# V for all key heads projected once and read back from HBM, and x loaded in four parts

**Profile.** The page is one execution under the profiler, slowest core; times in us unless marked ns, Lnnn a source line. Parts: engine busy times, 40 slices in busy tenths (PEclk is TensorE's granted clock), DMA queues, the critical chain, the costliest instruction groups (busy, mean ns, idle before and its releaser), DMA issues. The chain is left out here.

```text
span 3495.6 us, 50282 instructions
## 1 busy us (share of the span) xinstructions
PE 2935.5 (84%) x16336; PEld 2314.2 (66%) x16336; DVE 2162.8 (62%) x3738; ACT 1594.0 (46%) x3214; POOL 1406.9 (40%) x1294
## 2 busy tenths in 40 slices
PE   5899998998999539951589999999999638888998
PEld 4676676676776438951478888888887524555787
DVE  5655556556556336645589999999999671222232
ACT  2444434444434124412377777777777322222221
POOL 2645645556455120021056666666666421111000
PEclk8999999999999769985799999999999868888999
DMA  1000000000000133311233233233332300000000
GB/s 74 1 1 1 16 1 2 16 1 1 7 1 1 69 110 120 123 53 52 63 106 119 96 119 120 94 119 117 106 115 95 100 6 6 7 6 0 1 0 24
DMA packets 122608, 180.64 MB, mean 52 GB/s; under 512 B 11108, under 2 KB 95076, under 8 KB 119528
## 3 DMA queue, kind: packets, MB, share of 16 engines
q1 hardware_dynamic: 119272, 168.99, 14.5%
q0 software_dynamic: 3072, 8.39, 0.8%
HBM read 155.33 MB, written 22.02 MB: 51 GB/s over the span
## 5 line engine op out<-in xcount | busy, mean ns | idle before, releaser
L653 POOL TENSOR_TENSOR attn_probs<-attn_probs,attn_rinv 128x1024 f32<-128x1024 f32 (+6 forms) x256 | 355.7, 1396 | 349.4 <-DVE attn_rinv L503 340.1
L581 ACT ACTIVATE attn_probs<-attn_score,attn_nmax 128x1024 f32<-128x1024 f32 (+6 forms) x256 | 213.7, 835 | 238.5 <-DVE attn_nmax L498 236.3
L388 PE MATMUL attn_bank<-attn_pT,attn_V 128*128 128x512 f32 (+3 forms) x832 | 320.2, 537 | 0.9 <-ACT attn_pT L458 0.9
L645 POOL TENSOR_TENSOR attn_rs<-attn_raw,attn_rope 64x512 f32<-64x512 f32 x160 | 238.7, 1492 | 199.1 <-ACT attn_raw L558 192.8
L407 PE MATMUL attn_score<-attn_kT,attn_qT 128*128 128x512 f32 (+3 forms) x1248 | 311.7, 379 | 5.8 <-ACT attn_probs L581 5.8
L1727 ACT ACTIVATE ssm_decay<-ssm_decay,ssm_tab 128x128 f32<-128x128 f32 x1024 | 312.3, 393 | 0.0
L417 PE MATMUL attn_tbank<-main_ident,attn_probs 128*128 128x128 f32 x1376 | 204.9, 282 | 75.2 <-DVE attn_pT L456 59.1
L388 PEld LDWEIGHTS attn_bank<-attn_pT,attn_V 128*128 128x128 f32 x832 | 160.5, 197 | 152.3 <-issue 132.1
L1644 PE MATMUL ssm_ybank<-ssm_wout,ssm_yg 128*128 128x256 f32 x1024 | 245.4, 383 | 3.1 <-issue 3.0
L407 PEld LDWEIGHTS attn_score<-attn_kT,attn_qT 128*128 128x128 f32 x1248 | 219.4, 193 | 42.3 <-issue 5.8
L1599 PE MATMUL ssm_gbank<-mamba_xT,ssm_wg 128*128 128x256 f32 x1536 | 234.6, 301 | 7.6 <-DVE ssm_gate L1801 7.6
(11 more groups left out here) (275 smaller groups left out, 6466.5 us busy)
## 6 DMA issues: line engine op xcount, KB each, us to landing
ssm_decay<-sums_rows SPq DMA_DIRECT2D x128, 512.0 KB, 3.7
ssm_eacb<-decay_rows SPq DMA_DIRECT2D x224, 128.0 KB, 3.0
ffn_w_in<-moe_w_dram SPq DMA_DIRECT2D x16, 1024.0 KB, 6.2
moe_in<-disp_zeros SPq DMA_DIRECT2D x4, 1280.0 KB, 8.5
ffn_rows<-moe_in SPq DMA_DIRECT2D x8, 640.0 KB, 7.1
moe_out<-ffn_result SPq DMA_DIRECT2D x8, 640.0 KB, 6.5
ssm_wx_in<-ssm_wx_dram SPq DMA_DIRECT2D x8, 512.0 KB, 5.4
ssm_wg_in<-ssm_wg_dram SPq DMA_DIRECT2D x8, 512.0 KB, 4.6
```

Source lines behind the costliest of these rows:

```text
L388: last = nc.tensor.matmul(out[:, q0:], V[b][:, j, :], pT[c][:, j, q0:], start=(j == 0), stop=(j == nb - 1))
L581: nc.scalar.activation(probs[u % NP][:, 0:keys_of(i)], score[u % 2][:, 0:keys_of(i)], ACT.Exp, bias=nmax[:, u % NP:u % NP + 1], scale=1.0, ...
L645: nc.gpsimd.tensor_tensor(rs[i][lo:lo + DH // 2, :], raw[i][half, :], rope[half, table, c * BANK:(c + 1) * BANK], ALU.mult).then_inc(sin_d ...
L653: nc.gpsimd.tensor_tensor(row, row, rinv[:, u % NP:u % NP + 1].broadcast_to([P, keys_of(i)]), ALU.mult)\
```

**Timings so far.**

| what | value |
|---|---|
| median of 3 runs | 3487.86 us (3487.6 to 3495.66) |
| the profiled execution, and its span | 3497.35 us, 3495.6 us |
| TensorE busy in the span | 2935.5 us (84%) |
| VectorE, ScalarE, GpSimd busy | 2162.8, 1594.0, 1406.9 us |
| mean granted TensorE clock | 0.914 |
| first normalization on VectorE | from 9.58 to 31.24 us |
| in it: statistics, their sums, normalized rows, one rest of 512 columns | 5.32, 1.15, 5.26, 0.69 us |
| first weights rounded (ScalarE) and split (VectorE) | 1.48, 1.76 us |
| first score of attention | at 63.58 us |
| two halves of a rotation on GpSimd at a boundary of rounds | 3.02 us |
| V projection products (128 columns each) | 384, from 53.4 to 1014.4 us |

**Reference program.**

```python
x = x + attention(layernorm(x))

def attention(x):                       # B, S, D = 2, 1024, 256
    q = (x @ Wq.T).reshape(b, s, 16, 128)
    k = (x @ Wk.T).reshape(b, s, 4, 128)
    v = (x @ Wv.T).reshape(b, s, 4, 128)
    q = q * cos + rotate_half(q) * sin
    k = k * cos + rotate_half(k) * sin
    k, v = repeat(k, 4, axis=2), repeat(v, 4, axis=2)
    scores = einsum('bhqd,bhkd->bhqk', q, k) * 128 ** -0.5
    scores = where(iq >= ik - 128, scores, -inf)
    out = einsum('bhqk,bhkd->bhqd', softmax(scores), v)
    return out.reshape(b, s, 2048) @ Wo.T
```

**Modification.** The loading stage and the first normalization become one stage that works on x in four parts, and it also loads the first weights, the tables and the mask. The V items leave the list of the rounds. Ahead of the first score, 16 products of a tile of 128 tokens with Wv of all four key heads (512 columns) are made, copied to SBUF, written to HBM, and read back per key head and batch into the tiles that the V items filled. The weights of a round have 640 columns instead of 768.

```diff
+def attention_front_stage(nc, x_dram, x_sb, ident_dram, ident, xT, constants):
...
+    NQ4 = NT // 4
...
+            @block.sync
+            def _(sp):
+                rows = x_dram.rearrange("(i p) d -> p i d", p=P)
+                for q in range(NQ4):
+                    sp.dma_start(x_sb[:, 4 * q:4 * q + 4, :], rows[:, 4 * q:4 * q + 4, :]).then_inc(x_in[q], 16)
+                    if q == 0:
+                        sp.dma_start(ident[:, :], ident_dram).then_inc(ident_in, 16)
+                for dst, src in constants:
+                    sp.dma_start(dst, src).then_inc(constants_in, 16)
+                sp.wait_ge(constants_in, 16 * len(constants))
+
+            @block.vector
+            def _(dve):
+                v = nc.vector
+
+                def statistics(q):
+                    dve.wait_ge(x_in[q], 16)
+                    for i in range(4 * q, 4 * q + 4):
+                        v.bn_stats(stats[:, i, :], x_sb[:, i, :]).then_inc(stats_done, 1)
+                    for i in range(4 * q, 4 * q + 4):
+                        dve.wait_ge(stats_done, i + 1)
+                        v.bn_aggr(mv[:, i, :], stats[:, i, :]).then_inc(aggr_done, 1)
+                    dve.wait_ge(aggr_done, 4 * q + 4)
+                    v.tensor_scalar(rstd[:, 4 * q:4 * q + 4], mv[:, 4 * q:4 * q + 4, 1], LN_EPS, None, ALU.add).then_inc(var_done, 1)
+
+                def normalize(q):
+                    dve.wait_ge(sqrt_done, q + 1)
+                    v.reciprocal(rstd[:, 4 * q:4 * q + 4], std[:, 4 * q:4 * q + 4]).then_inc(rstd_done, 1)
+                    dve.wait_ge(rstd_done, q + 1)
+                    for i in range(4 * q, 4 * q + 4):
+                        v.tensor_scalar(xn[:, i, :], x_sb[:, i, :], mv[:, i, 0:1], rstd[:, i:i + 1],
+                                        ALU.subtract, ALU.mult).then_inc(rows_ready, 1)
+
+                def rest(t):
+                    dve.wait_ge(copied, t + 1)
+                    v.tensor_tensor(columns(t, xT[1]), banked(t), columns(t, xT[0]), ALU.subtract).then_inc(split, 1)
+
+                statistics(0)
+                for q in range(NQ4):
+                    if q + 1 < NQ4:
+                        statistics(q + 1)
+                    normalize(q)
+                    if q:
+                        rest(2 * q - 2)
+                        rest(2 * q - 1)
+                rest(2 * NQ4 - 2)
+                rest(2 * NQ4 - 1)
+
+            @block.tensor
+            def _(pe):
+                pe.wait_ge(ident_in, 16)
+                for t in range(NT // 2):
+                    pe.wait_ge(rows_ready, 2 * t + 2)
+                    if t >= 4:
+                        pe.wait_ge(split, t - 3)
+                    for j in range(2):
+                        for k in range(DK):
+                            last = nc.tensor.transpose(bank[t % 4][:, (j * DK + k) * P:(j * DK + k + 1) * P],
+                                                       xn[:, 2 * t + j, k * P:(k + 1) * P], ident[:, :])
+                    last.then_inc(transposed, 1)
+
+            @block.scalar
+            def _(act):
+                def root(q):
+                    act.wait_ge(var_done, q + 1)
+                    nc.scalar.activation(std[:, 4 * q:4 * q + 4], rstd[:, 4 * q:4 * q + 4], ACT.Sqrt).then_inc(sqrt_done, 1)
+
+                def copy(t):
+                    act.wait_ge(transposed, t + 1)
+                    nc.scalar.activation(columns(t, xT[0]), banked(t), ACT.Copy).then_inc(copied, 1)
+
+                root(0)
+                for q in range(NQ4):
+                    if q + 1 < NQ4:
+                        root(q + 1)
+                    copy(2 * q)
+                    copy(2 * q + 1)
...
-    first_items = [(kind, 1, 0, c) for kind in "kqv" for c in range(NG)]
+    first_items = [(kind, 1, 0, c) for kind in "kq" for c in range(NG)]
...
+        wv = [kT[1][i][:, :].rearrange("p (k n) -> p k n", k=DK) for i in range(2)]
+        values = oT[:, :, :].rearrange("p h (j d) -> p (h j) d", d=KVH * DH)
...
+                def load_qk(g):
+                    sp.dma_start(w_in[:, :, :], wqk_d[bass.ds(g, 1), :, :, :].rearrange("a p k n -> (a p) k n"))\
+                        .then_inc(qk_in, 16)
...
-                load_qkv(0)
-                sp.dma_start(rope[:, :, :], rope_d).then_inc(consts_in, 16)
-                sp.dma_start(mask[:, :], mask_d).then_inc(consts_in, 16)
-                load_wo(0)
+                def load_values(g, b):
+                    sp.dma_start(V[b][:, :, :], values_d[b, bass.ds(g, 1), :, :, :].rearrange("a p j d -> (a p) j d"))\
+                        .then_inc(v_in[b], 16)
+
+                for b in range(B):
+                    for half in range(2):
+                        first, end = half * 4, half * 4 + 4
+                        sp.wait_ge(tile_copied, b * QT + end)
+                        for g in range(KVH):
+                            sp.dma_start(values_d[b, g, :, first:end, :],
+                                         values[:, first:end, g * DH:(g + 1) * DH]).then_inc(values_out[half], 16)
+                    for half in range(2):
+                        sp.wait_ge(values_out[half], (b + 1) * 16 * KVH)
+                    load_values(0, b)
                 with sp.Fori(1, KVH) as g:
                     sp.wait_ge(w_split, g * B)
-                    load_qkv(g)
+                    load_qk(g)
+                    sp.wait_ge(item_done, place(g * B - 1, last_items[0]) + 1)
+                    load_values(g, 0)
+                    sp.wait_ge(item_done, place(g * B, last_items[0]) + 1)
+                    load_values(g, 1)
...
-                    elif kind == "v":
-                        wait(pe, v_copied, owner * NV + c + 1)
                     elif kind == "o":
                         wait(pe, o_copied, owner * NO + h * NG + c + 1)
                     else:
@@ -360,7 +463,7 @@
                     b = b if d == 0 else 1 - b
                     out = bank[parity(it, x)]
                     bank_free(it, x)
-                    if kind in "kqv" and d:
+                    if kind in "kq" and d:
                         pe.wait_ge(w_split, owner - b + B)
                     if kind in "kq":
                         n0 = (HG if kind == "k" else h) * DH
@@ -369,19 +472,11 @@
                                  for k in range(DK) for wp, xp in split_products((w, xT))]
                         for n, (wp, xp) in enumerate(pairs):
                             last = nc.tensor.matmul(out[:, :], wp, xp, start=(n == 0), stop=(n == len(pairs) - 1))
-                    elif kind == "v":
-                        for j in range(GT):
-                            t0 = b * S + (c * GT + j) * P
-                            pairs = [(xp[:, k, t0:t0 + P], wp[:, k, (HG + 1) * DH:])
-                                     for k in range(DK) for xp, wp in split_products((xT, w))]
-                            for n, (xp, wp) in enumerate(pairs):
-                                last = nc.tensor.matmul(out[:, j * DH:(j + 1) * DH], xp, wp,
-                                                        start=(n == 0), stop=(n == len(pairs) - 1))
...
-                        wait(pe, v_copied, owner * NV + NV)
+                        wait(pe, v_in[b], (owner - b) * (16 // B) + 16)
...
+                def value_tile(n):
+                    pe.wait_ge(wv_split, 1)
+                    wait(pe, tile_copied, n - 1)
+                    pairs = [(xp[:, k, n * P:(n + 1) * P], wp[:, k, :]) for k in range(DK) for xp, wp in split_products((xT, wv))]
+                    for m, (xp, wp) in enumerate(pairs):
+                        last = nc.tensor.matmul(score[1][:, n % 2 * BANK:(n % 2 + 1) * BANK], xp, wp,
+                                                start=(m == 0), stop=(m == len(pairs) - 1))
+                    last.then_inc(tile_done, 1)
+
+                for m, x in enumerate(first_items):
                     item(-1, 1, x)
-                pe.wait_ge(consts_in, 32)
+                    for n in range(4 * m, 4 * m + 4):
+                        value_tile(n)
                 scores(0, 0, 0)
+                pe.wait_ge(tile_copied, NT)
...
+                nc.vector.tensor_tensor(wv[1], wv_in[:, :, :], wv[0], ALU.subtract).then_inc(wv_split, 1)
...
-                def copy_values(it, b, x):
-                    c = x[3]
-                    wait(act, item_done, place(it, x) + 1)
-                    nc.scalar.activation(V[1 - b][:, c * GT:(c + 1) * GT, :],
-                                         bank[parity(it, x)][:, :].rearrange("p (j d) -> p j d", j=GT),
-                                         ACT.Copy).then_inc(v_copied, 1)
+                def copy_value_tile(n):
+                    act.wait_ge(tile_done, n + 1)
+                    if n in (QT, QT + 4):
+                        act.wait_ge(values_out[(n - QT) // 4], 16 * KVH)
```

(91 more changed lines are left out.)

**After the run.** Run time went down by 1.3%.

The kernel after took 3444.6 us (median of 4 runs, 3442.26 to 3452.59) against 3490.59 us for the kernel before on the same chip: ratio 0.9871, 95% interval 0.9849 to 0.9892. By the medians that is 46.0 us.

What follows compares the result with a forecast made beforehand. The prediction took TensorE to set the pace in the attention stage, though not at the start. Its terms summed as 3487.9 - 3.5 (first score) - 27 (loop) - 1 (weight split) = about 3456 us, range 3436 to 3472.

Steps and rivals of the forecast that it cites:

- The front: Loading stage: x in four parts lets VectorE end near 24 us instead of 31.24, TensorE start near 27 instead of 39.49.
- V ahead of the first score: Before the first score: 16 V tiles with four k and q items take 33 us against 24.1; 3.5 us gained.
- The first V item of a boundary: Between rounds: this item (2.88 us) precedes a 3.19 us wait for VectorE, so its removal only lengthens that wait.
- The second V item: Between rounds, behind the wait at low clock, 5.36 us: removal gains 2.7 to 5.1 us a boundary, 27 in all.
- Smaller weight split: In the loop of rounds: splitting the smaller weights gives about 1 us more.
- The way to the slow side: Value tiles at low clock put first score near 81 us, loop gives back only 5: about 3500 us; slower, chance 0.03.

**Why the prediction came out as it did.**

The main cause of the outcome is TensorE's work behind the long wait at each boundary between rounds, together with the half clock at which it ran. With 24 products put back there in the kernel after, and no bank or copy with them, it took 3493.99 us instead of 3444.6: 49.4 us, as much as the whole change had gained.

The measured 3444.6 us lie inside the forecast 3436 to 3472 and 11 us under the forecast 3456. The mechanism held in its main line, and two terms were mis-sized, both to the low side.

- **The front.** Forecast: TensorE starts near 27 us instead of 39.49. It started at 26.58, though VectorE's listed work adds up to 17.25 us and not the stated 17.7. With the front of the change alone the first score came at 51.05 us instead of 63.58 and the kernel took 0.9972 of the time before.
- **V ahead of the first score.** Forecast: 33 us from the first product to the first score, since six 512-column products were priced at 1.5 us, and 3.5 us gained in all. Measured: 29.3 us, six at 1.40 us (24 in 5.60), slow products only in the first 4.4 us, and the first score 7.7 us earlier.
- **The first V item of a boundary.** Forecast: its removal only lengthens the wait behind it. That was right: the stretch up to the transposes stayed 9.1 to 9.2 us with it gone or cut. Not foreseen: with its products cut alone the time at half clock around the boundaries rose from 64.8 to 81.9 us and attention ended 5.3 us later. The kernel took 1.0066 of the time before, 21 us more by the medians; the larger part of that stays unexplained.
- **The second V item, the largest term that was mis-sized.** Forecast: 2.7 to 5.1 us a boundary, 27 us in the loop, with the product behind it taking over part of the slow stretch. Measured: 38.1 us, 5.4 a boundary. Its 24 products are worth 2.9 us each time at full clock (2.88 us, the duration of the first item's), 20.2 us over seven. And the stretch at half clock was not passed on whole: it shrank from 64.8 to 30.6 us in sum, and half of that difference, 17.1 us, is time given back. The two make 37.3 of the 38.1 us.
- **Smaller weight split.** Forecast: 1 us. All of attention outside the two parts above gained 2.65 us, and no run tells the split's share.
- **The way to the slow side** (value tiles at the low clock throughout, first score near 81 us, about 3500 us) did not come: four V tiles took 6.33 us at first and 5.60 from then on, and with the whole change the boundaries spent less time at half clock (30.6 us for 64.8), though their waits were longer.

That putting 24 products back costs as much as the whole change gained is in part chance. At the last heads they cost 44.2 us, while the second V item and all else there had gained 38.1: the products came back behind the longer wait that the absence of the first V item leaves. In the kernel before, cutting the first item's products made the last heads 6.3 us longer (307.4 against 301.1), and 44.2 less 6.3 is 37.9.

One condition of the gain had not been seen in the forecast. With both V items cut to 4 products but kept as items, attention ended only 7.5 us earlier, since at a boundary the product with V waited 2.15 us for the PSUM bank of the first item, whose copy stood late in ScalarE's list. With those copies moved ahead, attention ended 36.4 us earlier than before, at 1140.59 us. Taking the items out of the list removes products and turns in the banks at once.

The Trainium skill, in "TensorE: Matmul & The Clock Gate", section "HAM oscillation — how this bites in real kernels", prices throttled time at half its length, as the extra over full clock. The traces agree to some us: half of the 34.2 us less at half clock is 17.1 us, beside 17.9 that the products leave of the 38.1. For the products put back the same sum gives 49.3 us (20.2 and half of 88.7 less 30.6) where the last heads grew by 44.2. Some of that half clock falls into the wait, where it costs nothing. Counted from the transposes to the next head alone, the sums are 38.8 beside 36.6 us gained and 44.9 beside 42.5 lost.

**What to carry to other kernels.**

Work of an engine is worth what stands behind its next wait: 24 products were worth nothing ahead of a wait that another chain ends, and over 5 us behind it. When work is taken from a list with shared buffers, look at who holds the buffer next; cutting the work and keeping its turn can show almost none of the gain. A wait followed by a dense stretch should be priced with the clock that TensorE is granted there, before and after, and not only with durations at full clock.

**What the runs showed of the hardware.**

- TensorE's granted clock fell to 0.50 around the end of a wait of 3.2 to 4.8 us, from 2.5 us before that end to 0.7 behind it, and stayed there for 3.4 to 13.7 us, TensorE being busy throughout once the wait had ended. A wait of 1.98 us in the kernel after (up to 539.46 us) was followed by 0.50 too. With less work behind the wait it came back sooner: 4.4 us on average in the kernel after, 9.3 before, 12.7 with the products put back. The Trainium skill, in "TensorE: Matmul & The Clock Gate", section "What's actually happening", says the gate has two states only; the trace agrees: full windows in these stretches read 0.50 or 1.00, others are mixtures.
- Less work ahead of such a wait went with more time at half clock behind it: 11.7 us a boundary with the first item cut, against 9.3, and attention ended 5.3 us later.
- The same rounds, started 12.5 us earlier, spent 54.4 instead of 64.8 us at half clock at the boundaries, and their last heads took 6.3 us less. A few microseconds of a small difference can be only that. It also means that some of the gain at the boundaries of the whole change may come from its earlier start; no run separates this.
- At the start the granted clock shown was 1.00 while six products of 512 columns took 2.93 us, against 1.52 for the same six later. The durations have to be read beside it.
- Written to HBM and read back, V cost TensorE no wait that the trace puts down to a transfer: the 16 writes of 256 KB landed in 3.2 us and the 8 reads of 512 KB in 3.3, in the median.
